# Second convolution from four-phase Toom-Cook products at seven points in place of two-level Karatsuba

**Profile.** One profiled execution on the slowest core, in us unless ns is written; L12 is line 12 of the kernel. 1 busy time (PEld: TensorE's weight loads), 2 busy tenths in 40 slices (PEclk: granted clock), 3 DMA queues, 4 the chain that ended last, 5 costly groups with the idle time before them and its releaser, 6 DMA issues.

```text
span 2366.3 us, 38073 instructions
## 1 busy us (share of the span) xinstructions
PE 2289.6 (97%) x15076; PEld 1504.9 (64%) x15188; DVE 1445.1 (61%) x3077; ACT 871.2 (37%) x1538; POOL 524.3 (22%) x481
## 2 busy tenths in 40 slices
PE   6579999999999999999999999999999999999998
PEld 5456575756657575665757667585766748576674
DVE  6856566656656665565666556566655756655553
ACT  4333333333333333333333343433333333333331
POOL 1012131312213131221313123131312313131130
PEclk9789999999999999999999999999999999999999
DMA  5312020312112031221202122120211112021011
GB/s 196 89 31 59 27 86 13 94 32 68 59 28 86 14 90 36 63 63 28 82 17 90 36 63 63 28 81 19 85 41 59 62 34 77 23 85 41 32 50 36
DMA packets 68777, 134.02 MB, mean 57 GB/s; under 512 B 8438, under 2 KB 12150, under 8 KB 68598
## 3 DMA queue, kind: packets, MB, share of 16 engines
q1 hardware_dynamic: 65958, 128.96, 17.7%
q10 hardware_dynamic: 2640, 2.62, 0.3%
HBM read 114.32 MB, written 17.24 MB: 56 GB/s over the span
## 4 chain that ended last, share of the span: by engine, by line
PE 93%; DVE 4%; ACT 1%; issue 1%; DMA 0%; POOL 0%; SPq 0%; DVEq 0%; ACTq 0%; POOLq 0%
PE ps L1485 37%; PE ps L1333 34%; PE ps L1431 14%; PE ps L1388 4%; PE ps L1416 1%; PE ps L1359 1%; DVE E L1212 1%; PE ps L1400 1%; PE ps L1346 1%; PE ps L522 1%; DVE E L1210 0%; PE ps L508 0%; ACT evac L851 0%; ACT evac L926 0%; PE ps L557 0%
## 5 line engine op out<-in xcount | busy, mean ns | idle before, releaser
L1485 PE MATMUL ps<-seq_hi,w_hi 128*128 128x256 f16 (+1 forms) x2560 | 699.8, 273 | 5.9
L1485 PE MATMUL ps<-seq_hi,w_lo 128*128 128x256 f16 (+1 forms) x2560 | 698.9, 273 | 0.0
L1485 PE MATMUL ps<-seq_lo,w_hi 128*128 128x256 f16 (+1 forms) x2560 | 698.8, 273 | 0.0
L820 POOL TENSOR_TENSOR a_lo<-E,a_hi 128x512 f16<-128x512 f32 x256 | 315.6, 1235 | 807.7 <-ACT a_hi L892 807.7
L1121 DVE SCALAR_TENSOR_TENSOR E<-E,adj 128x512 f32<-128x512 f32 x256 | 176.4, 694 | 366.3 <-ACT E L883 364.4
L883 ACT ACTIVATE E<-ps,nsq 128x512 f32<-128x512 f32 x256 | 175.9, 687 | 608.2 <-remote 280.2
L1485 PEld LDWEIGHTS ps<-seq_lo,w_hi 128*128 128x128 f16 x2560 | 250.5, 98 | 71.9
L1485 PEld LDWEIGHTS ps<-seq_hi,w_hi 128*128 128x128 f16 x2560 | 249.7, 98 | 44.9
L1485 PEld LDWEIGHTS ps<-seq_hi,w_lo 128*128 128x128 f16 x2560 | 249.4, 97 | 32.5
L827 POOL TENSOR_TENSOR a_hi<-h_hi,a_lo 128x512 f32<-128x512 f16 x64 | 73.3, 1166 | 567.1 <-ACT a_lo L963 567.1
L1431 PE MATMUL ps<-a_hi,m_lo 128*128 128x512 f16 x512 | 194.0, 379 | 0.0
(11 more groups left out here) (189 smaller groups left out, 3575.4 us busy)
## 6 DMA issues: line engine op xcount, KB each, us to landing
adj<-in_adj_t SPq DMA_DIRECT2D x256, 256.0 KB, 2.8
xrow<-in_x SPq DMA_DIRECT2D x16, 512.0 KB
tr<-in_x SPq DMA_DIRECT2D x32, 256.0 KB, 3.1
out<-c2f SPq DMA_DIRECT2D x32, 256.0 KB, 2.2
out<-tr SPq DMA_DIRECT2D x32, 256.0 KB, 2.2
xrow<-in_x SPq DMA_DIRECT2D x16, 484.0 KB
c2f<-in_x SPq DMA_DIRECT2D x32, 242.0 KB
w_raw<-in_weights SPq DMA_DIRECT2D x8, 512.0 KB, 4.6
```

The source lines that it names most:

```text
L820: nc.gpsimd.tensor_tensor(a_lo[:, j % T], E[:, j % 2], a_hi[:, j % T], ALU.subtract).then_inc(pool_alo, 1)
L1485: ins = nc.tensor.matmul(ps[:, bank, at:at + width], w[:, col:col + P], v[:, k, s, a:a + width], start=(k == 0 and a == 0 and i == 0), sto ...
```

**Old kernel.**

| | before |
|---|---|
| median of three runs | 2367.6 us |
| profiled execution | 2368.29 us, span 2366.3 us |
| granted TensorE clock, mean over the span | 0.986 |
| TensorE (PE) busy | 2289.6 us (97%), 15,076 matmuls and transposes |
| VectorE (DVE) busy | 1445.1 us (61%) |
| ScalarE (ACT) busy | 871.2 us (37%) |
| GpSimd (POOL) busy | 524.3 us (22%) |
| chain that ended last | PE 93%, DVE 4%, ACT 1% |
| of it, the second convolution (L1485) | 37% |
| of it, first convolution and gates (L1333) | 34% |
| of it, message pass (L1431) | 14% |

**Reference program.**

```python
h = relu(layernorm(x))
xc = transpose(h)                                         # channels first
c = relu(bn1(conv1d(xc, conv1_w, pad=0)))
c = bn2(conv1d(c, conv2_w, pad=8))                        # 17 taps: the second convolution
x_conv = transpose(relu(c + xc))
A = exp(-dist(h @ w_se.T + b_se)) * adj
x_nmp = A @ relu(h @ w_msg.T + b_msg)
x_in = concat([x_conv, x_nmp])
gi, gh = x_in @ w_ih.T + b_ih, h @ w_hh.T + b_hh
r, z = sigmoid(gi_r + gh_r), sigmoid(gi_z + gh_z)
x = x + (1 - z) * tanh(gi_n + r * gh_n) + z * h
```

**Change tried.** The four phases are now evaluated at seven points (1, -1, 2, -2, 1/2, 0 and infinity), each giving four tap products. The left-over tap is four products of its own on the four phases, so there are 32 tap products for each pair of halves. VectorE makes the point values of the data (`evaluate`) and the interpolation (`plus_minus`, `half_zero`, `left_over`, `last_part`). The weight sums rise from 5 to 11 for each input half, the weight splits fall from 9 to 7.

```diff
-    SPLITS = PLAIN + 9 * C
-    EARLY = PLAIN + 4
+    SUMS = 11
+    SPLITS = PLAIN + NP * C
+    EARLY = PLAIN + 2
...
-        PRODUCTS = {"Pe": (EE, True, 0, V), "Re": (EO, False, 2, V + 1), "Te": (SE, True, X02, V),
-                    "Po": (OE, False, 1, V + 1), "Ro": (OO, False, 3, V + 1), "To": (SO, False, X31, V),
-                    "Pg": (GE, True, X01, V), "Rg": (GO, False, X23, V + 1), "Tg": (GT, True, XALL, V)}
...
+        GROUPED = (("1", "2"), ("-1", "-2"), ("h", "0"), ("L1", "L2"), ("inf",))
+        BANK_C2 = ((0, 1, 2, 3, 0), (1, 0, 1, 2, 3))
+        PLUS, MINUS, HALF_ZERO, LEFT, INF = range(len(GROUPED))
+
+        def taps_of(name):
+
+            if name[0] == "L":
+                return [(None, int(name[1]))]
+            n = POINTS.index(name)
+            main = [((n, g), FOUR + n) for g in range(4)]
+            return main + {"0": [(None, 0)], "inf": [(None, 3)]}.get(name, [])
...
-            def split_sum(b, c):
...
+            def evaluate(b, c, part):
...
+                if part == 0:
...
+                    combine(mix[:, 1:3, :], x[:, 1:3, :], -0.5, x[:, 2:4, :], ALU.add)
+                    combine(row(0), x[:, 3, now], -0.5, x[:, 0, later], ALU.add)
+                    combine(row(3), x[:, 0, later], -0.5, x[:, 1, later], ALU.add)
+                    after(3)
+                    combine(rows_at(5, 1), two(L + 1, 2 * L - 1), 1.0, two(0, 2 * L), ALU.subtract)
+                    combine(rows_at(4, 3), two(L, 2 * L), 1.0, two(0, 2 * L + 1), ALU.subtract)
+                    return
+                after(5)
+                combine(rows_at(0, 2), two(L + 1, 2 * L - 1), 0.25, two(0, 2 * L), ALU.subtract)
+                combine(rows_at(4, 3), rows_at(5, 2), 0.25, rows_at(4, 2), ALU.add)
...
+                combine(row(1), row(0), 1.0, row(2), ALU.add)
...
+                combine(row(6), x[:, 0, later], 1.25, row(0), ALU.subtract)
+                after(13)
+                nc.vector.tensor_copy(seq_hi[:, c, FOUR:, 1:V + 2], mix[:, 1:8, 0:V + 1]).then_inc(t_step, 1)
+                after(14)
+                nc.vector.tensor_tensor(seq_lo[:, c, FOUR:, 1:V + 2], mix[:, 1:8, 0:V + 1],
+                                        seq_hi[:, c, FOUR:, 1:V + 2], ALU.subtract).then_inc(sum_done, 1)
...
+                def plus_minus(m):
...
+                    nc.vector.tensor_tensor(mix[:, 0:2, 0:V], plus, minus, ALU.add).then_inc(c2_step, 1)
+                    nc.vector.tensor_tensor(mix[:, 2:4, 0:V], plus, minus, ALU.subtract).then_inc(c2_step, 1)
...
+                def half_zero(m):
...
+                    for n, by in enumerate((1.0, 0.5, 0.25, 0.125)):
+                        nc.vector.scalar_tensor_tensor(z(Z[n]), ps[:, bank, 0:V], by, z(Z[n]), ALU.mult, ALU.add).then_inc(c2_step, 1)
...
                 reset(0)
                 if not last:
+                    evaluate(b + 1, 0, 0)
+                    evaluate(b + 1, 0, 1)
                     split_conv1(b + 1, 0)
-                    split_sum(b + 1, 0)
                 candidate(0)
                 if not last:
+                    evaluate(b + 1, 1, 0)
+                    message(b + 1, (0, 1))
+                    evaluate(b + 1, 1, 1)
                     split_conv1(b + 1, 1)
-                    split_sum(b + 1, 1)
                 difference(0)
                 if not last:
-                    message(b + 1, (0, 1))
+                    message(b + 1, (2, 3))
                 result(0)
-                if not last:
-                    message(b + 1, (2, 3, 4, 5))
                 reset(1)
                 if not last:
-                    message(b + 1, (6, 7))
+                    message(b + 1, (4, 5))
                 candidate(1)
                 if not last:
+                    message(b + 1, (6, 7))
                     embed(b + 1, False)
...
                     if j == T:
-                        pe.wait_ge(c2_step, summed(b, 1, 6))
+                        pe.wait_ge(c2_step, summed(b, 1, 11))
...
                 for t in range(T):
-                    between.setdefault((0, 22 + 7 * t), []).append(lambda t=t: distances(t))
-                    between.setdefault((1, 3 + 9 * t), []).append(lambda t=t: passing(t))
-                    between.setdefault((1, 4 + 9 * t), []).append(lambda t=t: distances(T + t))
+                    between.setdefault((0, 15 + 6 * t), []).append(lambda t=t: distances(t))
+                    between.setdefault((1, 2 + 7 * t), []).append(lambda t=t: passing(t))
+                    between.setdefault((1, 3 + 7 * t), []).append(lambda t=t: distances(T + t))
```

More of the change, by code:

```diff
@@ L77, in build @@
     BLOCK = 4 * D
-    EE, EO, OE, OO, SE, GE, SO, GO, GT = range(9)
+    POINTS = ("1", "-1", "-2", "0", "2", "h", "inf")
+    U_SCALE = {"1": -4.0 / 3.0, "-1": 4.0 / 9.0, "-2": -1.0 / 30.0, "0": -2.0, "2": 1.0 / 18.0, "h": -128.0 / 45.0, "inf": -4.0}
+    U_ORDER = ("0", "inf", "1", "-1", "2", "-2", "h")
+    NP = len(POINTS)
+    SUMS = 11
+    ARRIVES = {3: 0, 1: 1, 0: 2, 2: 3}
     PLAIN = 6
     WCHUNK = 2 * -(-OFF_TAPS // (2 * PLAIN))
-    SPLITS = PLAIN + 9 * C
-    EARLY = PLAIN + 4
+    SPLITS = PLAIN + NP * C
+    EARLY = PLAIN + 2
     assert weights.shape[1] == OFF_TAPS + 4 * C * BLOCK and H == 2 and C == 2 and T == 8 and TAPS == 17
@@ L177, in build @@
             w_raw = sb("w_raw", [P, 4, WCHUNK])
-            w_sum = h0[:].rearrange("p q d -> p (q d)")
+            w_tmp = sb("w_tmp", [P, 4, BLOCK])
+            tA, tB, tC, tD = (w_tmp[:, n] for n in range(4))
+            tE = h0[:].rearrange("p q d -> p (q d)")
             b1 = sb("b1", [P, NG, HC])
@@ L218, in build @@
[L218 to L223, removed]
+                    return w_raw[:, i % 4, 0:n], slice(lo, lo + n), WSCALE
@@ new lines, in piece, with nth @@
+                k, n = divmod(i - PLAIN, NP)
+                name = U_ORDER[n]
+                src = {"0": raw(0), "inf": raw(3), "1": tA, "-1": tC, "2": tD, "-2": tE, "h": raw(2)}[name]
+                lo = OFF_TAPS + (NP * k + POINTS.index(name)) * BLOCK
+                return src, slice(lo, lo + BLOCK), WSCALE * U_SCALE[name]
+            def nth(k, name):
+                return PLAIN + NP * k + U_ORDER.index(name)
+            LATE = {0: [("add", 0, n) for n in (4, 5, 6, 7)] + [("split", 0, "1"), ("split", 0, "-1")],
+                    1: [("add", 0, n) for n in (8, 9, 10)],
+                    2: [("split", 0, "2"), ("split", 0, "-2")],
+                    3: [("split", 0, "h"), ("split", 1, "0"), ("split", 1, "inf"), ("add", 1, 0), ("add", 1, 1)],
+                    4: [("add", 1, n) for n in (2, 3, 4, 5, 6, 7)],
+                    NG: [("add", 1, n) for n in (8, 9, 10)] + [("split", 1, "1"), ("split", 1, "-1")],
+                    NG + 1: [("split", 1, name) for name in ("2", "-2", "h")]}
@@ L225, in build @@
+            LATE_HIGH = [range(EARLY, EARLY + 4), range(EARLY + 4, EARLY + 7), (), (), range(EARLY + 7, SPLITS)]
             with nc.Block() as block:
@@ L260, in _ @@
                         else:
[L262 to L266, removed]
+                            arrival = i - PLAIN - 4
+                            if arrival == ARRIVES[3]:
+                                sp.wait_ge(w_used, nth(0, "inf") + 1)
+                                sp.wait_ge(w_summed, 10)
+                            elif arrival == ARRIVES[2]:
+                                sp.wait_ge(w_used, nth(0, "h") + 1)
                             else:
-                                sp.wait_ge(w_summed, 5)
+                                sp.wait_ge(w_summed, SUMS)
                             lo, n = OFF_TAPS + (i - PLAIN) * BLOCK, BLOCK
@@ L380, in add @@
[L380 to L388, removed]
+                    def add(k, n):
+                        w0, w1, w2, w3 = (raw(j) for j in range(4))
+                        dst, one, by, op, two = ((tA, w0, 1.0, ALU.add, w2), (tB, w1, 1.0, ALU.add, w3),
+                                                 (tC, tA, 1.0, ALU.subtract, tB), (tA, tA, 1.0, ALU.add, tB),
+                                                 (tD, w2, 4.0, ALU.add, w0), (tB, w3, 4.0, ALU.add, w1),
+                                                 (tE, tB, -2.0, ALU.add, tD), (tD, tB, 2.0, ALU.add, tD),
+                                                 (w2, w2, 0.25, ALU.add, w0), (w1, w3, 0.25, ALU.add, w1),
+                                                 (w2, w1, 0.5, ALU.add, w2))[n]
+                        if n < 2:
+                            for arrival in ((ARRIVES[0], ARRIVES[2]) if n == 0 else (ARRIVES[1], ARRIVES[3])):
+                                item = PLAIN + 4 * k + arrival
+                                dve.wait_ge(w_in[item % 4], 16 * (item // 4 + 1))
+                        wait(dve, w_summed, SUMS * k + (0, -3, 2, 3, 0, 4, 6, 7, 5, 6, 10)[n])
+                        if k > 0 and n in (0, 2, 4, 6):
+                            dve.wait_ge(w_used, nth(k - 1, {0: "1", 2: "-1", 4: "2", 6: "-2"}[n]) + 1)
```

(190 more changed lines are left out.)

178 lines of the change are left out of this document (62 added, 116 removed).

**Predicted.** TensorE, busy for 97% of the span, was taken to set the time through its matmul issue spacing. 2367.6 - 168 (matmuls) + 20 (start) + 30 (waits in the gates) is about 2250 us, range 2212 to 2290.

**After the run.** Run time went down by 4.1%.

The kernel after takes 2270.33 us (median of four, 2269.92 to 2271.95), 0.9591 of the time before, 95% interval 0.9574 to 0.9607. That is 97 us less. The time lies in the predicted range, 20 us above the predicted 2250.

The account below looks back on a forecast made before the run.

Parts of the forecast that it names:

- the number of matmuls: Second convolution on TensorE: 96 fewer matmuls a batch at 0.109 us each, 10.5 us a batch, 168 us over 16 batches.
- the start: Ahead of batch 0, nothing hides new work: weight sums and splits 10 us, first evaluation 10 to 12; 20 us summed.
- the wait in the gates: TensorE waiting at late message matmuls for VectorE to empty banks: 2 to 4 us a batch, 30 to 45 us in all.
- The work: VectorE's evaluation, beside TensorE's gates: an estimated 10.2 us against old sums of 4.2 us, 12 us more per batch.
- the subtraction: Gate stage: about 10 us of VectorE slack against 12 us of new work, leaving 2 to 4 us a batch of waiting.
- The rival: All 12 us of added VectorE work idles TensorE every batch, about 195 us, plus start's 10: about 2405 us; slower 0.04.

**Why the prediction was right in its direction and range, and 20 us too low.**

**The main cause is the number of matmuls, and it was sized well.** A batch has 96 fewer matmuls of 256 columns in the second convolution. They issue every 0.109 us on the engine that sets the time, so 168 us were expected. On the kernel before, with only those matmuls left out, the time fell from 2367.0 to 2204.3 us, 163 us. In the changed kernel the convolution stage of a batch is 10.31 us shorter, 165 us in 16 batches. Of the 163 us the change keeps 97; the gates take back 45 us and the start 22. The 0.2 us a batch that is missing from 10.5 is a wait at the start of the stage, where the last batch's rows now come sooner and TensorE waits 0.19 us for VectorE to empty their bank.

**The start was sized well.** The new weight sums and the first evaluation were put at 20 us. The first product of batch 0 comes 21.7 us later than before: VectorE begins the layer norm at 114.2 instead of 101.6 us, 12.6 us later where the weight sums and splits were put at 10, and 9.1 us more pass from there to the product, where 10 to 12 were put down for the evaluation. The two misses have opposite signs, so the good sum is partly luck.

**The step that failed is the wait in the gates, which was taken too small.** The prediction named the right place: VectorE, with 12 us more to do among the gates, would empty the message banks late and let TensorE wait 2 to 4 us a batch. It then wrote 30 to 45 us for that, though 15 batches of 2 to 4 us are 30 to 60, and put the lower end, 30, into the sum. Measured are 2.98 us a batch, 45 us. That alone is 15 of the 20 us; the matmuls and the start make up most of the rest.

**Why the wait is there was not as predicted.** The prediction took about 10 us of slack from 12 us of work, and 2 to 4 us were left. The work was sized well: the evaluation of one half takes 9.4 us where nothing runs beside it (10.2 predicted), the old sums took 4.1, so a batch has 10.6 us more. But the subtraction isn't what happened, and that it came out beside 2.98 us is luck. Half of TensorE's wait, 1.23 of 2.45 us, isn't for VectorE to empty a message bank, as predicted, but for ScalarE to empty the banks of the first convolution, into which the first messages go. With all combining steps of the evaluation left out, the gate stage has its old 55.6 us, so they do bring the wait. But VectorE's whole work fits into the gates, as long as it neither stands still in the queue nor runs beside GpSimd; in the changed kernel it is busy for 42.7 us of the 58.6. With the evacuation of the next batch's first convolution moved ahead of the candidate's tanh on ScalarE, and GpSimd's subtractions in the gates cut to one column, the stage takes 55.63 us, as before the change, and the kernel 2226.2 us.

What made TensorE wait is two things together. One is a queue through three engines: the candidate on VectorE stands behind the evaluation, the tanh on ScalarE waits for it, and the evacuation that VectorE's second evaluation needs stands behind the tanh, which leaves VectorE idle for 2.87 us. The queue was there before the change, when its evacuation ended 4.0 us ahead of the matmul that needs the bank; the evaluation makes it 5.3 us later. The other is that VectorE's steps take longer beside GpSimd: with the queue broken, three steps of 1.37 us took 3.30 beside a GpSimd subtraction, and 1.36 again with that subtraction cut. Breaking the queue alone gave 15 us (2255.5 us), taking GpSimd's work away alone 22 us (2248.5 us), both 44 us.

**The rival did not come.** The slower outcome needed all 12 us of new work as TensorE idle time in each batch. A quarter of it became one, 2.98 us: VectorE was busy for only 31.6 of the 55.6 us of the stage before and had idle time to fill.

The Trainium skill, "SBUF — State Buffer", section "Who interferes with whom", says that a VectorE instruction with two SBUF inputs contends with a GpSimd instruction that reads SBUF, and that one with a single SBUF input, outside the two-port modes, does not. The trace agrees: evaluation steps with two SBUF inputs went from 1.37 to 3.30 us for three of them beside GpSimd's difference. The candidate, with one input in PSUM, took 0.68 us a step on the mean after the change, and 1.27 us for two steps also where a GpSimd message subtraction ran beside the second. Casts of 128 by 32, with a single SBUF input, did go from 0.18 to up to 1.07 us beside GpSimd; whether they ran in a two-port mode, no row shows.

**What to carry to other kernels.**

When the limiting engine's work is cut and a neighbour's rises, price the cut by issue spacing and then read, stage by stage, what stands in front of each wait in the neighbour's queue and in the queues that feed it: here a tanh that waited for VectorE held up an evacuation that VectorE itself needed. Free time on an engine is worth less than its idle rows say where another engine's work falls into it: fill the idle time, and the two now run side by side and may slow each other. So change the order and look again at the durations, not only at the waits.

**What the runs showed of the hardware that was not expected.**

The same VectorE instruction can take three times as long beside GpSimd. Of the three first steps of an evaluation, 1.37 us alone and 3.30 us beside a GpSimd subtraction, the two one-row steps went from 0.42 to 1.39 us each. GpSimd paid too: the two subtractions of its difference took 2.69 us there in place of 2.28.

The kernel before already showed it, and the prediction priced every step without it: in the gates of the same batch, the same step of the result (two SBUF inputs) took 1.16 us beside a GpSimd message subtraction and 0.69 us without one (timelines of VectorE and GpSimd before):

```profile
1094.92 1.16 DVE L1280 SCALAR_TENSOR_TENSOR a_hi<-a_hi,a_lo 128x512 f32<-128x512 f32 x1
1097.19 0.69 DVE L1280 SCALAR_TENSOR_TENSOR a_hi<-a_hi,a_lo 128x512 f32<-128x512 f32 x1
1094.87 1.74 POOL L814 TENSOR_TENSOR m_lo<-mf,m_hi 128x256 f16<-128x256 f32 x2 [8.33 <-ACT m_hi L870]
```

Which steps are hit depends on when they fall. In the whole kernel the weighting of a piece (128 by 512, two SBUF inputs) rose from a mean of 694 to 809 ns; in the batch looked at, two of its sixteen weightings take 1.65 us beside a GpSimd subtraction, and none did before. With the matmuls alone cut on the kernel before the mean rose to 812 ns, without any new VectorE work, while one step of the recombination fell from 838 to 418 ns. There the price was paid where it was hidden: that kernel still gained 163 us.
